# Three waits of GpSimd in a transformer kernel: two taken out, one made to ask for its own slot

**Trace summary.** One profiled execution on the slowest core, in us unless ns is written; L12 is line 12 of the kernel. 1 busy time (PEld: TensorE's weight loads), 2 busy tenths in 40 slices (PEclk: granted clock), 3 DMA queues, 4 the chain that ended last, 5 costly groups with the idle time before them and its releaser, 6 DMA issues.

```text
span 1437.1 us, 17900 instructions
## 1 busy us (share of the span) xinstructions
PE 1051.4 (73%) x5079; PEld 693.3 (48%) x5082; DVE 978.1 (68%) x3100; ACT 670.8 (47%) x1767; POOL 491.2 (34%) x474
## 2 busy tenths in 40 slices
PE   2888865645566727778576659788899883888999
PEld 1766632423344515555354334433344452666887
DVE  5555577888548788777886876752867858775332
ACT  1444436633266625556323744335776653533321
POOL 5333336502244424444535720043434423321100
PEclk9999977756578758887655889889999895899999
DMA  3000110000000000000001001101111120223344
GB/s 125 30 14 25 29 50 1 0 0 1 0 14 18 14 0 27 5 17 9 1 1 52 1 1 59 45 22 48 52 45 45 48 74 15 75 70 93 114 138 123
DMA packets 41106, 53.88 MB, mean 37 GB/s; under 512 B 6112, under 2 KB 20080, under 8 KB 41008
## 3 DMA queue, kind: packets, MB, share of 16 engines
q1 hardware_dynamic: 40336, 50.80, 11.4%
q0 software_dynamic: 672, 1.98, 0.4%
HBM read 51.71 MB, written 1.05 MB: 37 GB/s over the span
## 4 chain that ended last, share of the span: by engine, by line
PE 49%; DVE 28%; ACT 8%; issue 7%; POOL 6%; DVEq 1%; DMA 0%; another core or an unknown queue 0%; SPq 0%; POOLq 0%; ACTq 0%
PE psum L1682 7%; PE psum L1693 6%; PE psum L1668 6%; PE psum L1453 2%; PE psum L1271 2%; PE psum L1760 2%; PE psum L1429 2%; PE psum L1547 2%; PE psum L1411 2%; PE psum L1767 2%; PE psum L1349 2%; POOL Wk L680 2%; PE psum L1501 2%; DVE h L1893 2%; ACT far L998 2%
## 5 line engine op out<-in xcount | busy, mean ns | idle before, releaser
L2191 DVE TENSOR_TENSOR big<-psum,qe 128x512 f32<-128x512 f32 x106 | 72.8, 687 | 155.0 <-PE psum L1693 75.4
L1147 ACT ACTIVATE qe<-psum 128x512 f32<-128x512 f32 x106 | 62.3, 596 | 124.4 <-PE psum L1682 120.3
L1668 PE MATMUL psum<-big,wexp 128*128 128x256 f32 (+1 forms) x340 | 115.8, 455 | 0.0
L998 ACT ACTIVATE far<-far,half_far,fmul 128x128 bf16<-128x128 bf16 x256 | 102.9, 487 | 22.7 <-DVE hit L1966 22.7
L1979 DVE MAX8 near<-Wk 128x8 f32<-128x128 f32 x512 | 103.0, 275 | 0.0
L637 POOL TENSOR_SCALAR veps<-mv 128x4 f32<-128x4 f32 x34 | 8.4, 246 | 274.0 <-DVE mv L1886 274.0
L1271 PE MATMUL psum<-ident,h 128*128 128x128 f32 x172 | 37.5, 347 | 79.5 <-DVE h L1893 53.5
L735 POOL TENSOR_TENSOR Wk<-Wk,far 128x1024 f32<-128x1024 f32 x32 | 68.2, 2135 | 67.5 <-ACT far L998 67.5
L1668 PEld LDWEIGHTS psum<-big,wexp 128*128 128x128 f32 x340 | 69.0, 203 | 30.0 <-issue 21.9
L1349 PE MATMUL psum<-ident,Wk 128*128 128x128 f32 x256 | 47.8, 356 | 44.7 <-POOL Wk L680 41.6
L1693 PE MATMUL psum<-xin,wexp 128*128 128x512 f32 x128 | 70.4, 633 | 13.0 <-DVE far L2191 7.8
(11 more groups left out here) (343 smaller groups left out, 2901.3 us busy)
## 6 DMA issues: line engine op xcount, KB each, us to landing
wexp<-in_mg SPq DMA_DIRECT2D x48, 256.0 KB, 2.6
wexp<-in_mu SPq DMA_DIRECT2D x48, 256.0 KB, 2.9
wexp<-in_md SPq DMA_DIRECT2D x48, 256.0 KB, 3.0
w<-in_aw SPq DMA_DIRECT2D x8, 256.0 KB, 2.9
w<-in_w2a SPq DMA_DIRECT2D x8, 256.0 KB, 2.6
wqkv<-in_aw SPq DMA_DIRECT2D x8, 192.0 KB, 2.2
ctxt<-in_ctx SPq DMA_DIRECT2D x5, 256.0 KB, 4.5
xin<-in_x SPq DMA_DIRECT2D x4, 256.0 KB, 3.3
```

What stands on the lines that cost most here:

```text
L998: ins = act.activation(far[t][:, hd, :], far[t][:, hd, :], ACT.Identity, bias=half_far[:, 0:1], scale=fmul[t][:, hd:hd + 1])
L1668: mm = pe.matmul(bank(4)[:, 0:w], wd[l % 2][:, c + j, :], hid_of[k >= EARLY][k % CH][:, j * w:(j + 1) * w], start=first and j == 0, stop=l ...
L2191: dve.tensor_tensor(hid_of[k >= EARLY][k % CH], bank(U_BANK[k]), sg_of[k >= EARLY][k % 2], ALU.mult).then_inc(hu_done, 1)
```

**Old kernel.**

| | before |
|---|---|
| time, median of 3 runs (lowest to highest) | 1439.53 us (1438.94 to 1439.61) |
| the profiled execution: its time, its span | 1438.94 us, 1437.1 us |
| TensorE (PE) busy | 1051.4 us, 73% |
| VectorE (DVE) busy | 978.1 us, 68% |
| ScalarE (ACT) busy | 670.8 us, 47% |
| GpSimd (POOL) busy | 491.2 us, 34% |
| chain that ended last | PE 49%, DVE 28%, ACT 8%, issue 7%, POOL 6% |
| the chain from 79.14 to 80.24 us, in the second encoder layer | DVE L1901, DVE L1906, DVE L2406 |
| rowo additions (L887) | 8 of 1.27 us; idle before, 4.1 us, ended by L1906 of VectorE |

**Computes.**

```python
def _encoder_layer(x, ...):
    h = _layernorm(x, ln1_s, ln1_b)
    q, k, v = h @ Wq + bq, h @ Wk + bk, h @ Wv + bv      # 16 heads of 8
    attn = _linear_attention(q, k, v)                    # with elu(q) + 1 and elu(k) + 1
    x = x + (attn @ Wo + bo)
    h = _layernorm(x, ln2_s, ln2_b)
    h = jax.nn.relu(h @ W1 + b1) @ W2 + b2
    return x + h
...
x = x + _L0_ffn_ref(_layernorm(x, axis=-1), ...)
x = x + _L1_attn_ref(_layernorm(x, axis=-1), ...)        # x + attn @ w_out_w.T + w_out_b, on the normalized x
```

**Change tried.** In `residual_base`, slot s waits for its own normalized h (`both(s, ...)`), where both slots waited for slot 1's. In the encoder loop of the first half, the wait for the last `q_pos` ahead of the two rowo additions and the wait for slot 1's `ln_h` ahead of the two row2 additions are gone. No arithmetic is changed.

```diff
--- before.py
+++ after.py
@@ -692,7 +692,7 @@
 
                 xs = xs_of[hf]
 
-                pool.wait_ge(ln_h, both(1, hf * NLN + (LN_D + 1)))
+                pool.wait_ge(ln_h, both(s, hf * NLN + (LN_D + 1)))
                 pool.tensor_tensor(xs[s][:, :, :], xs[s][:, :, :], bc(ratt[1][:, P:2 * P]), ALU.add).then_inc(base_done, 1)
                 pool.wait_ge(base_done, 2 * nth(s, hf + 1) - 1)
                 pool.tensor_tensor(xs[s][:, :, :], xs[s][:, :, :], h[s][:, :, :], ALU.add).then_inc(base_done, 1)
@@ -881,14 +881,11 @@
                         met(pool)
                         pool.tensor_scalar(part(kp, u), part(kk, u), 0.0, None, ALU.max).then_inc(k_relu, 1)
                     pool.wait_ge(wo_in, i * 32 + 32)
-
-                    pool.wait_ge(q_pos, nth_unit(UNITS - 1, i + 1))
                     for s in SL:
                         pool.tensor_tensor(xb[s][:, :, :], xs[s][:, :, :], bc(rowo[:, :]), ALU.add).then_inc(xbo_done, 1)
                     for s in SL:
                         ln_rsqrt(s, n0 + l * 2 + (LN_A + 1))
                     pool.wait_ge(w2_in, i * 32 + 32)
-                    pool.wait_ge(ln_h, both(1, n0 + l * 2 + (LN_A + 2)))
                     for s in SL:
                         pool.tensor_tensor(xb[s][:, :, :], xs[s][:, :, :], bc(row2[:, :]), ALU.add).then_inc(xb2_done, 1)
                 for s in SL:
```

**Effect.** Change in run time: +0.88%.

| | before | changed |
|---|---|---|
| time, median of 5 runs (lowest to highest) | 1438.94 us (1435.57 to 1439.61) | 1449.41 us (1447.85 to 1454.92) |
| the profiled execution: its time, its span | 1438.94 us, 1437.1 us | 1452.73 us, 1450.9 us |
| VectorE (DVE) busy | 978.1 us | 998.0 us |
| GpSimd (POOL) busy | 491.2 us | 491.9 us |

The ratio is 1.0088, with a 95% interval from 1.0063 to 1.0111: the kernel became slower by about 12.7 us by the ratio, 10.5 us by the medians. VectorE is busy for 19.9 us more with the same instructions.

The account below looks back on a forecast made before the run. The prediction took a serial chain of small steps across engines, carried by VectorE, as the bound where the change acts. Its terms summed to 11.9 us, less about 1 for TensorE's clock: 1450.5 us, range 1444 to 1455.

Parts of the forecast that it names:

- That the waits gained nothing by going: The three waits removed: taking them out does not shorten VectorE's chain, since nobody waits for these GpSimd additions.
- That VectorE stands for GpSimd, read from one meeting elsewhere: Trace before: a VectorE scalar_tensor_tensor of 0.68 us took 4.10 us, standing until a GpSimd tensor_tensor of 3.6 us was done.
- The term of 8.4 us for the additions of the output bias row: First-half encoder layers: GpSimd's additions start ahead of VectorE's last pair; about 2.1 us later per layer, 8.4 over four.
- the clock give back about 1 us: Whole kernel: a changed TensorE clock may give back about 1 us of the summed 11.9 us.
- The term of 2.4 us for residual_base in the second half: Second half: the normalization stands for two GpSimd additions; TensorE waits for VectorE right behind, so all 2.4 us count.
- The term of 0.9 us for residual_base in the first half: First half: TensorE is busy meanwhile and GpSimd's earlier end gives some back, leaving about 0.9 us of loss.
- The term of 0 to 0.3 us for the feed-forward bias additions (row2): Encoder layers: row2 additions hold the last normalization about 2 us, but TensorE reaches it later; 0 to 0.3 us in all.
- The sum: Whole kernel: 8.4 + 0.2 + 2.4 + 0.9 = 11.9 us slower, of which the clock may give back about 1.

**Why the prediction was right in direction and size, and where its terms missed.**

**The main cause.** Without the wait for the last q_pos, GpSimd's two additions of the output bias row (two inputs from SBUF, 1.27 us each) start just before VectorE's last two operations of the attention input, which also read two tensors from SBUF. Each of these stands until one addition is done: 1.47 and 1.48 us instead of 0.42. That is 2.1 us in each of four encoder layers, on the chain that sets the end. With this wait alone taken out, the kernel took 1450.12 us against 1437.64 (ratio 1.0086, 1.0058 to 1.0114), as much as with the whole change (1.0088, 1.0063 to 1.0111); with this wait alone put back into the changed kernel it took 1438.64 against 1438.25 (1.0007, 0.9992 to 1.0023).

**That the waits gained nothing by going: right for the wait that costs.** The prediction said that nobody waits for GpSimd's additions. With two memsets put ahead of those of the output bias row, which made them start later still, the time stayed (0.9997, 0.9985 to 1.0009). For the additions behind the two other waits no run delays them; with either of these two waits changed alone, the kernel was not faster.

**That VectorE stands for GpSimd, read from one meeting elsewhere: right.** The profile of the kernel before had one place where the same kind of VectorE operation, with a median of 0.71 us, took 4.10 us beside a GpSimd operation of 3.99 us, of which 3.55 were left when it began. (The prediction gives the two as 0.68 and 3.6 us; 3.61 is the median of that GpSimd operation, so it too was longer in this meeting.) Two runs bear the mechanism out. Additions of half the length made the two operations 0.93 and 0.94 us long instead of 1.47 and 1.48, and the kernel took 1443.84 us, 5.8 us above before instead of 12.4; of the stretch around them in the second layer, 16.71 us before, whole additions made 18.82 and halves 17.73. Memsets of 2.70 us at the same moment left the two operations at 0.42 us. The Trainium skill says in "SBUF — State Buffer", section "Who interferes with whom", that a VectorE instruction with two SBUF inputs contends with a GpSimd instruction that reads SBUF, not with one that only writes it. It calls the shared pair of ports an exclusive lock and has the order of issue decide who blocks. By that rule the memsets cost nothing and the additions block; the traces agree with both (0.42 and 1.47 us). They agree less for the relu ahead of the additions, which reads SBUF too: a VectorE operation that started 0.06 us after this relu of 0.84 us took 0.61 us and ended ahead of it.

**The term of 8.4 us for the additions of the output bias row: right for what it named.** The two groups of operations are busy for 23.8 us instead of 15.4 in the run without that wait, 8.4 us. The layers of the changed kernel took more than that in its profile, 10.65 us. In the fourth layer the attention part took 18.82 us instead of 16.72, the 2.1 us and nothing else. In the first three it took 20.72, 19.80 and 20.11 us instead of 17.54, 16.71 and 16.71, and there TensorE's clock fell as well: held up by VectorE for 1.02 and 1.22 us, it did the 16 products behind these pauses in 4.18, 3.50 and 3.80 us instead of 2.20 (in the first layer its granted clock was 0.50, that is 1.2 GHz, from 42.86 to 48.80 us, where the kernel before had 1.00, 2.4 GHz). The feed-forward parts of the layers gave back 1.1 us. The first layer:

```profile
40.80 1.49 DVE L1903 SCALAR_TENSOR_TENSOR qT<-qe,qT 128x256 f32<-128x256 f32 x1
...
40.93 0.71 PE L1728 MATMUL psum<-vv,big 128*128 128x130 f32 x4 [1.02 <-DVE big L1898]
...
42.86 4.18 PE L1734 MATMUL psum<-kvs,qT 128*128 128x144 f32 x16 [1.22 <-DVE kvs L2404]
```

The prediction had the clock give back about 1 us over the whole kernel. In the encoder of the profiled execution it took 2.25: there that step missed in its sign. It is not so in each execution. With the wait for q_pos alone taken out, the same pauses stood in all four layers, but the 16 products were slow in the first one only (3.87 us), and the layers took 8.14 us more than before.

**The term of 2.4 us for residual_base in the second half: the step that failed.** The prediction let GpSimd's base additions meet slot 1's last normalization there, and said that all of the delay counts, since TensorE waits right behind it. The delay was there, 2.02 us in the changed kernel (the normalization 3.13 us instead of 1.11). But TensorE, which ran the key projections behind it at a granted clock of 0.81 before, was granted 1.00 after the longer pause, and the stretch became 2.01 us shorter (12.76 to 10.75 us). The net was 0.0 us. The step took durations of TensorE at the lower clock as fixed. With residual_base alone changed, the kernel took 1438.51 us against 1438.28 (1.0003, 0.9987 to 1.0019).

**The term of 0.9 us for residual_base in the first half: half its size.** The stretch from the first half's last norm to the next one took 16.94 us instead of 16.53, 0.41. All three profiled kernels with this edit have 16.93 or 16.94 us there, and the five without it 16.51 to 16.53. Why it is less than 0.9 is not shown.

**The term of 0 to 0.3 us for the feed-forward bias additions (row2): not settled.** The normalization takes 3.02 us instead of 1.11, and TensorE starts its transpositions no later, as forecast. But with this wait alone taken out the kernel took 1440.76 us against 1437.64 (1.0018, 1.0002 to 1.0034), and no stretch of its profile shows the loss. Together with the change of residual_base it cost 1.0 us (-1.2 to 3.3).

**The sum** of 11.9 us less 1 for the clock was near the measured 10.5 us (by the medians; 12.7 by the ratio), and part of that is luck. In the profiled execution the two terms for residual_base were 2.9 us too high, and 4.6 us came in where the clock was to give back 1: 2.25 in the encoder and 2.35 in the cross attention behind it (151.97 to 154.32 us), both likely from a lower granted clock. That execution lies 3.3 us above the median, and how much the clock took in the others is not known.

**What to carry to other kernels.**

A wait of an engine that is off the critical path may be there to keep its memory accesses off another engine's. Before taking one away, look at what VectorE does in the microsecond that is laid open: here its operations with two SBUF inputs stood still beside GpSimd's additions of two SBUF tensors, each for one whole addition (1.47 us instead of 0.42). Short additions cost less than long ones (0.93 us beside halves). A memset cost these operations nothing, and VectorE's masking, which reads its product from PSUM, kept its 0.41 us beside the later half additions. A normalization from SBUF to SBUF is another case: see the next section.

**What the runs showed of the hardware.**

- A memset is harmless to one kind of VectorE operation and perhaps not to another. A scalar_tensor_tensor with two SBUF inputs stayed at 0.42 us beside a GpSimd memset. In the kernel before, two of the normalizations (tensor_scalar with one tensor input, from SBUF to SBUF, median 0.34 us) took 5.29 and 5.09 us beside three memsets in a row and ended within 0.15 us of the last one. No run takes these memsets away, so that they are the cause is read from the times alone. The memsets in the timeline of GpSimd, and the line's own durations (min/median/max in ns):

```profile
18.15 5.29 POOL L828 MEMSET S<- 128x2048 f32 x3
```

```profile
L1893 DVE TENSOR_SCALAR h<-xin,mv,rstd x16: 327/340/5287, 16.9 to 361.8; 128x128 f32<-128x128 f32 x16
```

- Not every reading GpSimd instruction holds VectorE for its whole span. A scalar_tensor_tensor that started 0.06 us after a relu of 0.84 us (L882, one input) ended ahead of it and took 0.61 us instead of 0.42; beside an addition it took 1.47. Whether the relu holds VectorE for only a part of its span, or its span in the profile is too long, is not shown.
- Where two GpSimd additions follow each other directly, one waiting VectorE operation got in between: that is why two operations stand for one addition each. Of the four normalizing instructions of 1.11 us in all, the first two stood for one addition each (1.28 and 1.30 us), and the four took 3.02, not more. Beside the three memsets above, none got in between: two normalizations stood for all three.
- A pause of TensorE can cost or give back as much as the pause itself, and the same pause need not do the same twice. After pauses of 1.02 and 1.22 us the 16 products behind them took 4.18, 3.50, 3.80 and 2.20 us in the four layers of the changed kernel, and 3.87 and three times 2.20 with the wait for q_pos alone taken out. Before the product behind the second half's last norm, TensorE idled 6.2 us instead of 4.17, and the key projections then ran at a granted clock of 1.00 instead of 0.81, in all three profiled kernels with that edit.
